# First layer of a graph network: one tile of edges per slot, sums kept in four PSUM banks, block ends without conditions

## The diff under test

A chunk is one tile of 128 edges, and so is a slot: 880 slots, which are worked on in 440 pairs; the ring holds 24 of them, in bytes as before. The two tiles of a pair may belong to different blocks. TensorE reads the block of each tile into a register and adds the tile to one of four PSUM banks, chosen by the block number modulo 4; VectorE's running sum is gone. At a block end TensorE closes the bank with a product of zeros, ScalarE reads it from PSUM, and TensorE clears it with another product of zeros. Whether blocks have ended is asked after every four slots, which are now four tiles. The conditions inside a block end are gone: the projection of the block before is always done, and for the first block a projection of zeros ahead of the stage stands in. The tables of both layers are built from tiles of 128.

```diff
 P = 128
-CHUNK = 2 * P
+CHUNK = P
 WINDOW = P // 2
 RING = 4
-LONG = 12
+LONG = 24
 f32, i32 = mybir.dt.float32, mybir.dt.int32
 ALU = mybir.AluOpType
 ACT = mybir.ActivationFunctionType
...
     NG = -(-NC // P)
     NW = 2 * NB
-    NT = -(-E // P)
     NS = NC + NB - 1
+    NS += NS % 2
+    FP = NS // 2
+    LP = LONG // 2
     TURN = 8
-    TS = NT + NW - 1
+    TS = NC + NW - 1
     TS += TS % 2
     PAIRS = TS // 2
     MODULUS = 1 << NB.bit_length()
     COUNTS = 8
     assert COUNTS > GROUP
-    assert MODULUS ** GROUP <= 1 << 24 and LONG % GROUP == 0
+    assert MODULUS ** GROUP <= 1 << 24 and LONG % GROUP == 0 and NS % GROUP == 0
     AW = D + HEADS
     HALF = AW // 2
...
-            at = finished[0:1, it.n:it.n + 1] if it.fixed else finished[0:1, bass.ds(it.n, 1)]
-            return engine.value_load(at, min_val=0, max_val=MODULUS ** GROUP - 1)
-
-        def each_finished(engine, it, block_end):
-
-            if not it.exists or not (it.r % GROUP == GROUP - 1 or (it.fixed and it.n == NS - 1)):
+        def slot_block(engine, it, t):
+
+            at = it.n * 2 + t
+            at = block_of[0:1, at:at + 1] if it.fixed else block_of[0:1, bass.ds(at, 1)]
+            return engine.value_load(at, min_val=0, max_val=NB - 1)
+
+        def sum_bank(blocks):
+
+            return (blocks + (GROUP - 1)) % GROUP * 512
+
+        def group_ended(it):
+
+            return it.exists and it.r % (GROUP // 2) == GROUP // 2 - 1
+
+        def each_counted(engine, it, block_end):
+
+            if not group_ended(it):
                 return
-            digits = slot_finish(engine, it)
-            with engine.If(digits > 0):
-                for i in range(it.r % GROUP + 1):
-                    blocks = engine.snap(digits // MODULUS ** i % MODULUS)
-                    with engine.If(blocks > 0):
-                        block_end(blocks, i)
-
-        def each_counted(engine, it, block_end):
-
-            if not it.exists or not (it.r % GROUP == GROUP - 1 or (it.fixed and it.n == NS - 1)):
-                return
-            at = group_ends[0:1, it.n:it.n + 1] if it.fixed else group_ends[0:1, bass.ds(it.n, 1)]
+            at = it.n * 2 + 1
+            at = group_ends[0:1, at:at + 1] if it.fixed else group_ends[0:1, bass.ds(at, 1)]
             ends = engine.value_load(at, min_val=0, max_val=COUNTS * (NB + 1) - 1)
 
             def rest(k):
-                if k <= it.r % GROUP:
+                if k < GROUP:
                     with engine.If(ends % COUNTS > k):
                         block_end(engine.snap(ends // COUNTS + k))
...
 
-            run_steps(pool, NS, 0, 0, gather0, LONG, peeled=1)
+            run_steps(pool, FP, 0, 0, gather0, LP, peeled=1)
 
 
             pool.wait_ge(kv_stored, 32 * NB)
-            pool.wait_ge(rows_stored, 64 * NB)
+            pool.wait_ge(rows_stored, 64 * NB + 64)
 
...
 
             def turned_rows(count):
                 act.wait_ge(turned, count)
-                nc.scalar.activation(h1T, bank[:, 3, :], ACT.Copy).then_inc(h1T_ready, 1)
+                nc.scalar.activation(h1T, bank[:, 4, :], ACT.Copy).then_inc(h1T_ready, 1)
 
             def edges0(turn, place):
-                it = Item(turn, place, LONG, NS, LONG)
+                it = Item(turn, place, LP, FP, LP)
                 if it.exists:
                     it.wait_ring(act, xg_gathered, 32, back=1)
                     act.sem_inc(go, 1)
-                    nc.scalar.activation(gather_rows[:, 2 * it.r:2 * it.r + 2], slot_column(first_rows, it),
+                    nc.scalar.activation(gather_rows[:, 2 * it.r:2 * it.r + 2], pair_columns(first_rows, it),
                                          ACT.Copy).then_inc(index_ready, 1)
-                it = Item(turn, place, -1, NS, LONG)
-
-                def block_end(blocks, i):
-                    it.wait(act, added)
-                    nc.scalar.activation(hidden, block_sum[:, i, :], ACT.Identity, bias=b_gcn_col[:, :]).then_inc(hidden_ready, 1)
-                    with act.If(blocks > 2):
-                        attention_rows(before_last(blocks, 2))
-                    with act.If(blocks > 1):
-                        turned_rows(before_last(blocks))
+                it = Item(turn, place, -1, FP, LP)
+
+                def block_end(blocks):
+                    act.wait_ge(closed, blocks)
+                    nc.scalar.activation(hidden, wide[:, bass.ds(sum_bank(blocks), P)], ACT.Identity,
+                                         bias=b_gcn_col[:, :]).then_inc(hidden_ready, 1)
+                    turned_rows(blocks)
+                    attention_rows(blocks)
                     act.wait_ge(x1_var_ready, blocks)
                     nc.scalar.activation(scale[:, 0:1], spread[:, 0:1], ACT.Sqrt).then_inc(x1_std_ready, 1)
                     act.wait_ge(x1_norm_ready, blocks)
                     nc.scalar.activation(h1, x1, ACT.Relu, bias=shift[:, 0:1], scale=scale[:, 0:1]).then_inc(h1_ready, 1)
 
-                each_finished(act, it, block_end)
-
-            run_steps(act, NS, LONG, 1, edges0, LONG, peeled=1)
-            attention_rows(NB - 1)
-            turned_rows(NB)
-            attention_rows(NB)
+                each_counted(act, it, block_end)
+
+            run_steps(act, FP, LP, 1, edges0, LP, peeled=1)
+            attention_rows(NB + 1)
+            turned_rows(NB + 1)
+            attention_rows(NB + 2)
 
 
             act.wait_ge(kv_stored, 32 * NB)
...
-            link(nc.vector.memset(block_sum.rearrange("p g n -> p (g n)"), 0.0))
+            nc.vector.memset(zeros, 0.0).then_inc(zeros_ready, 1)
             dve.wait_ge(weights_in, 64)
             dve.wait_ge(beta_in, 16)
+            nc.vector.memset(h1T, 0.0)
...
                 nc.vector.tensor_tensor(x_in, x_in, bias_fc, ALU.add).then_inc(x_with_bias, 1)
-                with dve.If(blocks > 1):
-                    dve.wait_ge(rows_stored, before_last(blocks) * 64)
-                    dve.sem_inc(go, 1)
+                dve.wait_ge(rows_stored, blocks * 64)
...
 
             def edges0(turn, place):
-                it = Item(turn, place, -1, NS, LONG)
-                if it.exists:
-                    it.wait(dve, summed)
-                    it.wait(dve, added, back=1)
-                    nc.vector.scalar_tensor_tensor(block_sum[:, it.r % GROUP, :], block_sum[:, (it.r - 1) % GROUP, :],
-                                                   slot_scalar(same_block, it),
-                                                   bank[:, it.r % 2, 0:P], ALU.mult, ALU.add).then_inc(added, 1)
-                it = Item(turn, place, 3, NS, LONG)
-                if it.exists:
-                    it.wait(dve, summed, back=LONG)
+                it = Item(turn, place, 2, FP, LP)
+                if it.exists:
+                    it.wait(dve, summed, back=LP)
                     for t in range(2):
                         last = nc.vector.tensor_scalar(onehot_w[:, 2 * it.r + t, :], column[:, :],
-                                                       slot_column(dst_in_block, it, t), slot_column(weight_of, it, t),
+                                                       pair_scalar(dst_in_block, it, t), pair_scalar(weight_of, it, t),
                                                        ALU.is_equal, ALU.mult)
                     last.then_inc(onehot_w_ready, 1)
                 def block_end(blocks):
-                    with dve.If(blocks > 2):
-                        values_out(before_last(blocks, 2))
+                    values_out(blocks)
                     first_residual(blocks)
 
 
-                each_counted(dve, Item(turn, place, -1, NS, LONG), block_end)
-
-            run_steps(dve, NS, 3, 1, edges0, LONG, peeled=1)
-            values_out(NB - 1)
-            values_out(NB)
+                each_counted(dve, Item(turn, place, -1, FP, LP), block_end)
+
+            run_steps(dve, FP, 2, 1, edges0, LP, peeled=1)
+            values_out(NB + 1)
+            values_out(NB + 2)
 
 
             dve.wait_ge(kv_stored, 32 * NB)
-            dve.wait_ge(rows_stored, 64 * NB)
+            dve.wait_ge(rows_stored, 64 * NB + 64)
 
             nc.vector.memset(onehotT[WINDOW:P, :, :, :], 0.0)
             nc.vector.memset(q_ring[WINDOW:P, :], 0.0).then_inc(rows_cleared, 1)
...
                 pe.wait_ge(h1_ready, count)
                 for k in range(KT):
-                    last = nc.tensor.transpose(bank[:, 3, k * P:(k + 1) * P], h1[:, k * P:(k + 1) * P], ident[:, :])
+                    last = nc.tensor.transpose(bank[:, 4, k * P:(k + 1) * P], h1[:, k * P:(k + 1) * P], ident[:, :])
                 last.then_inc(turned, 1)
 
-            def project(count):
-
-                pe.wait_ge(h1T_ready, count)
+            def products():
+
                 for i, done in ((1, None), (2, kv_projected), (0, projected)):
                     for k in range(KT):
-                        last = nc.tensor.matmul(bank[:, 4 + i, :], h1T[:, k * P:(k + 1) * P],
```

(153 more changed lines are left out.)

126 lines of the change are left out of this document (45 added, 81 removed).

## What the kernel has to compute

```python
edge_index = jnp.stack([src, dst])
h = jnp.maximum(_layernorm(x, axis=-1), 0.0)
# first layer: graph convolution
xg = h @ W_gcn                                   # 512 -> 128
msg = xg[src] * edge_weight[:, None]
g = jax.ops.segment_sum(msg, dst, num_segments=N) + b_gcn
x = x + g @ W_fc.T + b_fc                        # 128 -> 512
h = jnp.maximum(_layernorm(x, axis=-1), 0.0)
# second layer: attention over the same edges, 8 heads of 64
Q, K, V = h @ Wq, h @ Wk, h @ Wv
score = jnp.exp(jnp.clip(jnp.einsum('ehd,ehd->eh', K[src], Q[dst]) / 8, -5.0, 5.0))[..., None]
wV = jax.ops.segment_sum(V[src] * score, dst, num_segments=N)
Z = jax.ops.segment_sum(score, dst, num_segments=N)
h = h + (wV / (Z + 1e-06)).reshape(N, D)
out = x + (h - mean(h)) * rsqrt(var(h) + 1e-05) * bn_gamma + bn_beta   # over the nodes
```

## Where the time went without the edit

| | us |
|---|---|
| median of three runs | 3514.66 (3508.02 to 3516.05) |
| the profiled execution, its own time | 3523.31 |
| its span | 3521.4 |
| TensorE matmul busy | 2740.9 (78%) |
| VectorE busy | 2452.4 (70%) |
| GpSimd busy | 2225.3 (63%) |
| ScalarE busy | 1855.0 (53%) |

### One profiled run, no edit

One profiled execution on the slowest core, in us unless ns is written; L12 is line 12 of the kernel. 1 busy time (PEld: TensorE's weight loads), 2 busy tenths in 40 slices (PEclk: granted clock), 3 DMA queues, 4 the chain that ended last, 5 costly groups with the idle time before them and its releaser, 6 DMA issues.

```text
span 3521.4 us, 71586 instructions
## 1 busy us (share of the span) xinstructions
PE 2740.9 (78%) x10748; PEld 1348.3 (38%) x10749; DVE 2452.4 (70%) x4801; ACT 1855.0 (53%) x7107; POOL 2225.3 (63%) x2799
## 2 busy tenths in 40 slices
PE   5857778777878778788888888888888888888780
PEld 3634444444444444333333333333333333333230
DVE  5664545454545454488888888888888888888876
ACT  2601212121212111388888888888888888888430
POOL 0147777777777676377777777777777777777300
PEclk9978898888888988999999999999999999999995
DMA  4413433333333333587888887888887888888638
GB/s 123 137 42 116 122 107 117 108 115 114 118 106 116 112 104 120 164 267 270 268 273 271 271 270 267 271 274 275 270 274 265 281 274 269 275 275 274 227 106 243
DMA packets 268010, 699.99 MB, mean 199 GB/s; under 512 B 41820, under 2 KB 88492, under 8 KB 267776
## 3 DMA queue, kind: packets, MB, share of 16 engines
q0 software_dynamic: 163328, 547.48, 47.5%
q1 hardware_dynamic: 104448, 150.45, 13.9%
HBM read 617.52 MB, written 80.24 MB: 198 GB/s over the span
## 4 chain that ended last, share of the span: by engine, by line
PE 29%; issue 26%; POOL 18%; DVE 10%; DMA 10%; DVEq 4%; POOLq 1%; SPq 1%; ACT 0%; ACTq 0%
PE bank L1376 16%; POOL arena L745 11%; DMA arena<-kv_rows,gather_rows 7%; POOL arena L770 6%; PE bank L1388 5%; PE bank L1456 2%; DVE arena L1163 2%; PE bank L1422 2%; DVE arena L1216 1%; POOL arena L758 1%; DVEq L536 1%; DVE arena L1156 1%; PE bank L1395 1%; DVEq L1163 1%; DVE arena L1203 1%
## 5 line engine op out<-in xcount | busy, mean ns | idle before, releaser
L876 ACT ACTIVATE arena<-arena 128x64 f32<-128x64 f32 x5104 | 1269.1, 334 | 15.1
L745 POOL DMA_INDIRECT arena<-kv_rows,gather_rows x928 | 905.0, 975 | 500.6 <-issue 440.9
L733 POOL DMA_INDIRECT arena<-xg_rows,gather_rows x928 | 889.0, 958 | 522.9 <-issue 237.0
L1422 PE MATMUL bank<-arena 128*128 x1856 | 932.4, 625 | 315.6 <-DVE arena L1203 219.0
L1203 DVE TENSOR_TENSOR arena<-arena,bank 128x1024 f32<-128x1024 f32 x464 | 565.8, 1219 | 286.3 <-PE bank L1422 159.4
L1422 PEld LDWEIGHTS bank<-arena 128*128 128x128 f32 x1856 | 318.0, 191 | 751.6 <-issue 751.5
L1376 PE MATMUL bank<-arena 128*128 128x512 f32 x1176 | 549.9, 626 | 23.0 <-DVE arena L1149 16.4
L1216 DVE TENSOR_REDUCE arena<-arena 128x16 f32<-128x1024 f32 x464 | 561.3, 1210 | 0.0
L1441 PE MATMUL bank<-arena 128*64 128x260 f32 x3712 | 519.2, 398 | 12.0 <-DVE att L1194 10.8
L1156 DVE SCALAR_TENSOR_TENSOR arena<-arena,att,bank 128x128 f32<-128x128 f32 x464 | 159.5, 344 | 525.6 <-PE bank L1388 399.0
L1388 PE MATMUL bank<-arena 128*128 128x128 f32 x1856 | 346.3, 330 | 202.1 <-DVE arena L1156 145.3
(11 more groups left out here) (160 smaller groups left out, 1728.7 us busy)
## 6 DMA issues: line engine op xcount, KB each, us to landing
kv_rows<-arena SPq DMA_DIRECT2D x49, 512.0 KB
arena<-in_x_dram SPq DMA_DIRECT2D x96, 256.0 KB, 2.7
arena<-xg_rows,gather_rows POOLq DMA_INDIRECT x928, 2.7
arena<-kv_rows,gather_rows POOLq DMA_INDIRECT x928
x_rows<-arena SPq DMA_DIRECT2D x98, 128.0 KB
h_rows<-arena SPq DMA_DIRECT2D x98, 128.0 KB
q_rows<-arena SPq DMA_DIRECT2D x49, 256.0 KB
arena<-q_rows SPq DMA_DIRECT2D x98, 128.0 KB, 4.7
```

Of the source, the lines that this page charges most:

```text
L733: pool.indirect_dma_start(out=xg_in[:, 2 * it.r + t, :], out_offset=None, in_=xg_dram, in_offset=bass.IndirectOffsetOnAxis(ap=gather_rows[ ...
L745: pool.indirect_dma_start(out=kv_in[:, it.r % RING, t, :], out_offset=None, in_=kv_dram, in_offset=bass.IndirectOffsetOnAxis(ap=gather_row ...
L876: last = nc.scalar.activation(message[:, it.r % RING, t, h, 0:DH], kv_in[:, it.r % RING, t, D + h * DH:D + (h + 1) * DH], ACT.Copy, scale= ...
L1422: last = nc.tensor.matmul(bank[:, 2 * (it.r % 2) + t, :], onehotT[:, it.r % 2, t, :], q_ring[:, bass.ds(windows[t] % QR * D, D)], start=Tr ...
```

## Measured

The kernel now needs 22.3% more time.

The changed kernel takes 4303.34 us (median of four runs, 4296.5 to 4306.42) against 3515.36 us for the kernel before beside it: a ratio of 1.2227, interval 1.2198 to 1.2256, or 788 us more. The span of the profiled execution is 4299.1 us.

What follows compares the result with a forecast made beforehand. TensorE was taken to bound the first layer's edge stage at 24.2 us per block, 49 x 0.4 = 20 us more; dummy projection up to 11 and longer tables about 5 made +36, so 3550 us, range 3435 to 3690.

Steps and rivals of the forecast that it cites:

- the terms for the reads and the checks: TensorE, first layer's edge stage: bank-number reads add 2.5 to 4.5 us per block, two more checks per block 2 us.
- a check that finds no end: TensorE, edge stage: each such check leaves a gap of about 0.9 to 1.4 us; 220 checks against 116.
- the turn of the loop: TensorE, edge stage: each return to the loop's start costs 2.7 us and stays as frequent as before.
- The prediction's own terms: TensorE per node block, edge stage: 23.8 - 3 + 2 + 3.3 = about 26 us.
- hide behind queued matmuls: TensorE, edge stage: some added cost overlaps queued matmuls, so 24.2 us per block was taken instead of about 26.
- GpSimd's floor: First layer's edge stage: GpSimd needs 0.955 + 0.30 = 1.255 us per gather, 22.5 us per block before the change.
- The prediction's removed terms: Edge stage: 48 fewer gathers take 60 us off GpSimd's floor; VectorE's additions and TensorE's waits, near 2 us per block.
- The projection of zeros ahead of the stage: Before the first layer's edge stage: the dummy projection adds up to 11 us.
- The prediction's strongest way to the other side: Edge stage: reads and checks hide behind matmuls, GpSimd bounds at 880 x 1.255 us, near 3440 us; faster overall 0.42.
- VectorE's addition: Edge stage: removing it, with TensorE's wait, saves about 0.2 us in each of some nine slots of a block.

## Looking back

### Why the prediction missed

The forecast was slower as the likelier side, 3550 us with a range of 3435 to 3690, 36 us more than before; the kernel took 4303.34 us, 788 us more than before. The direction was right, the size wrong by a factor of more than twenty. The main cause is that TensorE's instruction stream became the bottleneck of the first layer's edge stage, in two ways of about equal size. With one copy of the block end behind each check in place of four nested ones the kernel took 3839.43 us, 464 us less; without the register reads of the bank numbers 3811.18 us, 492 us less; with both edits 3403.46 us, 900 us less. The direction came from the terms for the reads and the checks, which were at work; the refetching of the loop, about half of the loss, stood in no term.

**The loop outgrew what TensorE holds of its code.** A turn of the loop carries the block end four times behind each of six checks, 480 matmuls of the code in all where there were 228. With three copies in place of four (366 matmuls) the kernel took 3877.47 us, so the fourth copy, which never runs on these edges, costs 426 us, 12 us for each of the 35 turns of the loop; with one copy (138 matmuls) it took 3839.43 us, 38 us less. Instruction traffic on queue q8 is 6.06 MB with four copies, 0.41 MB with three and 0.26 MB with one. TensorE's gaps of 2.5 us and more are 345 us in the edge stage of the changed kernel, and a packet of q8 starts inside 64 of these 67 gaps; with three copies or one no such gap is left between 300 and 1750 us. With the check every eight tiles, where a jump passes the same four copies but the loop has 252 matmuls, there is none either, and q8 carries 0.33 MB: it is the length of the loop, not of the jump.

The prediction priced a check that finds no end at 0.9 to 1.4 us and the turn of the loop at 2.7 us, and said that the turn "stays as frequent". The step that failed is this one: prices of jumps were read off a kernel whose loop is half as long, and off VectorE's timeline in place of TensorE's. The 2.7 us were real for VectorE: in the kernel before each of its 34 "issue" gaps of 2.5 us and more between 300 and 1400 us has a packet of its queue q14 inside, while TensorE had no packet of q8 in that stretch, and only 0.2 us of "issue" before its edge sum between 350 and 1480 us. What the longer loop would do to TensorE was put at nothing, and it cost 426 us, with gaps of up to 7.4 us. The price of a check itself was near: with the check every eight tiles the kernel took 3769.91 us, 70 us less than with one copy and the check every four, at least 0.6 us for each of 110 checks saved.

The Trainium skill, in "Runtime: NRT & Kernel Launch", section "Instruction fetch mechanics", states that each engine holds a small store of its instructions, 2048 for TensorE, refilled in blocks of 16 KiB or 256 instructions by a DMA queue of its own. This trace agrees for TensorE in what it can show: 370 packets of q8 carry 6.06 MB, 16 KiB each. The packets of q14, VectorE's queue, differ: 246 of them carry 2.01 MB, 8 KiB each. An estimate by that page: an fp32 matmul here being two weight loads and two passes, four instructions (1760 of each in the trace for 880 tiles), the loop has 480 x 4 = 1920 in its matmuls and 351 others in the program, about 2270, and with three copies 366 x 4 + 309, about 1770. The kernel without reads, with four copies, comes to 480 x 4 + 219, about 2140, and had the traffic too, so the step lies where the page's 2048 would put it. The section also states that a taken branch whose target is not in the current window of two blocks waits for a fetch. For TensorE these runs differ: the loop with three copies is about seven blocks long, and q8 carried 3 packets in it between 300 and 1750 us.

**Reading a bank number for each tile costs TensorE half a microsecond.** With one copy of the block end, taking out the reads and the banks chosen by them moves the kernel from 3839.43 to 3403.46 us: 436 us over 880 tiles, 0.50 us per tile. With the read kept and a fixed bank it took 3715.48 us, so 312 us, 0.35 us per tile, are the read, and 124 us the register in the matmul's address. The prediction estimated 0.3 to 0.5 us extra per pair of tiles and got 1.0. It had looked at the second layer, where two such reads per pair stand in a gap of 0.90 to 1.11 us, and took part of that gap as unrelated; two reads alone cost 0.7 us here. So this term was mis-sized, at less than half. The trace shows what TensorE's sequencer goes through before each tile: a load of 0.30 us and register operations of 0.05 and 0.15 us for the read, and one of 0.09 us for the address.

**The overlap was given too much.** The prediction's own terms added up to 26 us per block, and it took 24.2, as some would hide behind queued matmuls; no row was named for that. The changed kernel took 40.8. Only the tiles right behind a projection were free of gaps: seven tiles followed it in 1.86 us. Of the 828 tiles between 300 and 2200 us 612 had a gap of 0.1 us or more before one of their matmuls.

**The clock followed the gaps.** Not foreseen: the granted clock of the stretch from 350 to 1200 us fell from 0.89 to 0.67 of full speed, a mix of 1.2 and 2.4 GHz, once TensorE had idled in these gaps. The two matmuls of a tile that stands alone took 0.79 us in most places and 0.48 in others, and a projection of 24 matmuls kept TensorE busy for 11.9 us on average in place of 11.2. It isn't a separate cause: with reads and copies out, the clock was 0.87 again without any other change. It is contained in the 464 and 436 us, and no run parts it from them. The rows bound it: TensorE was busy for 27.2 us per block in the changed kernel (350 to 2200 us) and for 19.5 in the kernel of 3403 us (350 to 1200 us), so of the 900 us between them at most some 380 us are matmuls that take longer, by the lower clock and because single tiles no longer overlap, and the other 520 us are gaps.

**What was right.** GpSimd's floor of 1.255 us per gather held: without reads and with one copy the stage ran at 1.256 us per gather, and the kernel took 3403.46 us, 111 us less than before. The prediction's removed terms are of that size: the 60 us from 48 fewer gathers and the waits for TensorE, which were 56 us between 350 and 1480 us. How much of the waits the change itself takes away stays open, as this kernel leaves out the block sums, and as its one copy also ended VectorE's refetching (q14 at 0.23 MB in place of 1.77), which the kernel before still paid for. The two costs and this gain make up the measured time: 4303 - 464 (three copies) - 436 (reads and chosen banks) = 3403. The projection of zeros ahead of the stage was forecast at up to 11 us; TensorE's first tile came at 237.91 us in place of 225.63, 12 us later. The closing and clearing products, the new order inside a block end and its dropped conditions are all in the kernel of 3403 us, whose stage stands on GpSimd's floor, so they cost no time there.

The prediction's strongest way to the other side, reads and checks hidden behind the matmuls and a time near 3440 us, did not come about: GpSimd's floor was reached only with reads and copies taken out, at 3403 us.

### What to carry to other kernels

Count the instructions of the loop on each engine, with all nested copies that a branch normally passes: a copy that never runs is nearly free until the loop no longer fits, and then every turn pays for the refetch. The sign in a profile is the traffic of that engine's instruction queue, with its packets inside the engine's "issue" gaps. Take the price of a jump from the engine that will make it. And before a table read into a register is put on TensorE's path, price it per tile (here 0.35 us, 0.50 us with the address made from it), and set it against what it removes: VectorE's addition, which it replaced, had been waited for 128.7 us in 411 slots of two tiles, 0.3 us per slot, where the prediction had taken about 0.2.

### What the runs showed of the hardware

- Loop length acts as a step: 138 to 366 matmuls in TensorE's loop cost 38 us over the kernel, 366 to 480 cost 426 us, and q8's traffic steps from 0.41 to 6.06 MB.
- A second instruction queue, q14, moved 1.77 MB in the kernel before and 2.01 MB after; with one copy it moved 0.23 MB. Its packets are 8192 bytes each, q8's 16384. It goes with VectorE: one starts inside each of VectorE's "issue" gaps of 2.5 us and more in the edge stage, 34 of 34 before and 30 of 30 after, and with one copy there is neither. Whether q14 serves other engines too, no run here tells.
- A table read on TensorE takes its sequencer a load of 0.30 us and two register operations of 0.05 and 0.15 us, and the address made from it another 0.09 us.
- The clock drops with the gaps: the tile at 921.46 us, soon after a projection, took 0.48 us, and the two tiles after the gap of 6.93 us took 1.73 us together.
- The two effects add up nearly: 464 and 492 us one by one, 900 us together.
